# Residual stored tile by tile and attention inputs normalized one tile at a time, in a four-layer pre-norm block

**Profiler page.** The page is one execution under the profiler, slowest core; times in us unless marked ns, Lnnn a source line. Parts: engine busy times, 40 slices in busy tenths (PEclk is TensorE's granted clock), DMA queues, the critical chain, the costliest instruction groups (busy, mean ns, idle before and its releaser), DMA issues.

```text
span 281.2 us, 7377 instructions; the slowest of 8 cores (279.4 to 281.2 us)
## 1 busy us (share of the span) xinstructions
PE 229.7 (82%) x3148; PEld 142.4 (51%) x3148; DVE 217.5 (77%) x463; ACT 139.9 (50%) x207; POOL 148.4 (53%) x138
## 2 busy tenths in 40 slices
PE   0887999808989878799889649989878699999875
PEld 0344683304436554657647326657536465765553
DVE  1794467950999779698989994988989589998842
ACT  1022003081400749849468195549455937856950
POOL 8101056020627264668767553867857357887831
PEclk9998789956988999799999876999995799999999
DMA  7999000000000000000000000000001010110112
GB/s 151 302 342 322 13 5 0 0 0 0 0 0 0 5 0 3 1 3 2 2 0 5 0 0 3 0 5 0 2 2 37 3 37 3 40 40 0 40 40 77
DMA packets 5248, 10.45 MB, mean 37 GB/s; under 512 B 736, under 2 KB 2784, under 8 KB 5216
## 3 DMA queue, kind: packets, MB, share of 16 engines
q1 hardware_dynamic: 5216, 9.98, 11.2%
HBM read 7.88 MB, written 2.10 MB: 35 GB/s over the span
## 4 chain that ended last, share of the span: by engine, by line
PE 33%; ACT 26%; DVE 23%; issue 9%; POOL 4%; DMA 2%; ACTq 0%; SPq 0%; DVEq 0%; POOLq 0%
ACT C L408 9%; ACT V L398 8%; PE pair L269 8%; PE pair L259 6%; PE pair L283 5%; PE pair L216 5%; DVE KT L624 4%; ACT E L388 4%; PE pair L227 4%; ACT XN L359 4%; PE pair L309 3%; DVE total L609 3%; PE pair L299 2%; DMA XR<-xr 2%; DVE bn L647 2%
## 5 line engine op out<-in xcount | busy, mean ns | idle before, releaser
L269 PE MATMUL pair<-wq_sb,XN 128*128 128x512 f32 x128 | 62.2, 631 | 9.8 <-ACT XN L359 8.9
L408 ACT ACTIVATE C<-pair 32x512 f32<-32x512 f32 x64 | 40.5, 633 | 57.8 <-PE pair L283 57.2
L772 POOL TENSOR_TENSOR RA<-RA,RB 128x512 f32<-128x512 f32 x32 | 40.6, 1274 | 24.3 <-DVE RB L597 24.2
L398 ACT ACTIVATE V<-VT 32x512 f32<-32x512 f32 x64 | 40.2, 628 | 10.5 <-DVE VT L616 9.4
L269 PEld LDWEIGHTS pair<-wq_sb,XN 128*128 128x128 f32 x128 | 24.2, 199 | 37.8 <-issue 36.4
L777 POOL TENSOR_TENSOR RA<-RA,peak 128x512 f32<-128x512 f32 x32 | 33.9, 1062 | 17.3 <-DVE peak L605 17.3
L309 PE MATMUL pair<-o_sb,wl_sb 128*128 128x256 f32 x128 | 36.0, 430 | 3.2 <-ACT lin_sb L420 3.2
L359 ACT ACTIVATE XN<-X,norm 128x1024 f32<-128x1024 f32 x12 | 22.3, 1912 | 28.9 <-DVE norm L470 28.9
L609 DVE TENSOR_REDUCE total<-E 128x32 f32<-128x512 f32 x32 | 21.8, 682 | 12.4 <-ACT E L388 12.4
L283 PE MATMUL pair<-V,KT 128*32 128x64 f32 x1024 | 19.9, 232 | 13.8 <-DVE KT L624 13.7
L309 PEld LDWEIGHTS pair<-o_sb,wl_sb 128*128 128x128 f32 x128 | 25.6, 210 | 9.8 <-ACT lin_sb L420 4.2
(11 more groups left out here) (62 smaller groups left out, 323.1 us busy)
## 6 DMA issues: line engine op xcount, KB each, us to landing
XR<-xr SPq DMA_DIRECT2D x8, 306.0 KB, 8.0
X<-x SPq DMA_DIRECT2D x4, 512.0 KB, 12.4
y<-lin_sb SPq DMA_DIRECT2D x7, 256.0 KB, 2.3
wq_sb<-wq SPq DMA_DIRECT2D x2, 768.0 KB, 14.5
w_sb<-w SPq DMA_DIRECT2D x1, 640.0 KB, 8.5
wl_sb<-wl SPq DMA_DIRECT2D x2, 256.0 KB, 14.5
w_sb<-w SPq DMA_DIRECT2D x1, 256.0 KB, 11.6
rope_sb<-rope SPq DMA_DIRECT2D x1, 256.0 KB, 15.3
```

The source lines that it names most:

```text
L269: last = pe.matmul(kv_pair[t.t][:, u * BANK:(u + 1) * BANK], XN[t.batch][:, k, t.j * C + u * P:t.j * C + (u + 1) * P], wq_sb[:, t.layer, k ...
L398: last = act.activation(V4[rows, tb], VT[t.t % 2][rows], ACT.Copy)
L408: last = act.activation(C4[rows, cg].rearrange("p a e b -> p a b e"), CT[rows, :].rearrange("p (s b e) -> p b s e", s=S, b=TB), ACT.Copy, ...
L772: pool.tensor_tensor(ra, ra, RB[w][t.t % 2][:], ALU.add).then_inc(add_done[w], 1)
```

**Old kernel.**

| what | us |
|---|---|
| median of 2 runs (282.8 to 285.42) | 284.11 |
| profiled execution | 283.08 |
| span of its slowest core (eight cores: 279.4 to 281.2) | 281.2 |
| 32-partition transposes of the input norm, lines 490 and 508, 16 of them | 0.24 each |
| TensorE matmul busy | 229.7 (82%) |
| VectorE busy | 217.5 (77%) |
| GpSimd busy | 148.4 (53%) |
| ScalarE busy | 139.9 (50%) |

**Reference program.**

```python
def _gn(v, G=32, eps=1e-05):          # per image, groups of 8 channels, all 1024 tokens
    ...
    return ((g - m) / jnp.sqrt(s + eps)).reshape(v.shape)

# x: (16, 256, 32, 32)
x = x + _L0_conv_ref(_gn(x), ...)     # 3x3 conv, 8 groups of 32 channels, plus bias;
                                      # out.reshape(B, G, gout, L).transpose(0, 1, 3, 2).reshape(B, 256, 32, 32)
x = x + _L1_conv_ref(_gn(x), ...)     # 1x1 conv 256 -> 256, plus bias
x = x + _L2_conv_ref(_gn(x), ...)     # attention layer, as below
x = x + _L3_conv_ref(_gn(x), ...)     # the same with other weights

def _L2_conv_ref(x, w_qkv, w_lin, b_lin, n_heads):   # 16 heads of 16
    xt = jnp.transpose(x.reshape(b, c, n), (0, 2, 1))
    qkv = (xt @ w_qkv.T).reshape(b, n, n_heads, 3 * d_head)
    q, k, v = jnp.split(qkv, 3, axis=-1)
    q = jax.nn.softmax(_rope(q), axis=-1) * scale
    k = jax.nn.softmax(_rope(k), axis=-2)            # over the heads of one token
    context = jnp.einsum('bnhd,bnhe->bnde', k, v)    # per token
    o = jnp.einsum('bnhd,bnde->bnhe', q, context)
    o = jnp.transpose(o, (0, 1, 3, 2)).reshape(b, c, hh, ww)
    return jnp.einsum('bchw,oc->bohw', o, w_lin[:, :, 0, 0]) + b_lin[None, :, None, None]
```

**Patch.**

- X is kept in another column order: within each 16 columns, (j, g) in place of (g, j), so that four tokens of one tile lie side by side. The convolution's weights, the input x and the head order of layer A's query/key/value weights are permuted on the host to match; the residual of layer Bs is put back in natural order by GpSimd, in two operations, and the last tile's X with its bias is prepared ahead.
- Attention inputs are made for one tile at a time. In the loop tile t + 3 is made in step t, except tiles 8 and 12, which are made in steps 6 and 10 beside 9 and 13.
- At the entry the norm of image 0 for attention comes before the convolution norm of image 1, and the input of tile 0 before the rest. The tile with banks of its own is tile 2 instead of tile 1.
- The loads of x, w1, the attention weights and the second layer's weights wait for stages of the computation.
- The input norm trades statistics between two halves of the partitions, with two transposes in place of four (lines 490 and 508).
- The residual add of image 0, second half, goes from GpSimd to VectorE; 8 clock-keeping matmuls instead of 5 are asked for at the entry.

```diff
-EVENTS = [("conv0", 0), ("conv0", 1), ("conv1", 0), ("conv1", 1), (A, 0), (A, 1)]
+EVENTS = [("conv0", 0), ("conv1", 0), ("conv0", 1), ("conv1", 1), (A, 0), (A, 1)]
...
-def input_at(t):
-
-    p3 = tile(t.t - 3)
-    return (A, 1) if t.t == 1 else (Bs, p3.batch) if ends(p3) else None
+def late_input(t):
+
+    return t and t.layer == Bs and t.j == 0
...
         QB, CT, OT, W = banks[2:6]
         SPARE = banks[7]
 
-        kv_pair = [pairs[3 if t.t == 1 else 0] for t in TILES]
...
+        def quads(a):
+
+            return a.rearrange("p (e g j) -> p e g j", g=TB, j=TOK4)
+
+        def natural(a):
+
+            return a.rearrange("p (e j g) -> p e g j", g=TB, j=TOK4)
...
+            sp.wait_ge(x_norm_ready, 1)
             load_x(0)
+            sp.wait_ge(taps_done, 1)
             sp.dma_start(w1_sb[:], w1).then_inc(w1_loaded, 16)
             sp.dma_start(b1_sb[:], b1).then_inc(w1_loaded, 16)
             load_x(1)
+            sp.wait_ge(taps_done, 2)
...
+            sp.wait_ge(kv_done, 1)
...
                             rows = slice(r * CG, (r + 1) * CG)
                             image = XR[b][rows, q, kh:kh + ROWS, kw:kw + WW] if tap < TAPS else ones[rows, :]
...
+                        last.then_inc(taps_done, 1)
                 last.then_inc(conv_done, 1)
...
-            keep_clock(5)
+            keep_clock(8)
...
-                if t.t == 1:
+                if t.t == 2:
                     pe.wait_ge(l1_sum, B * 4)
                 elif t.t:
                     for d in done:
-                        pe.wait_ge(d, 1 if t.t == 2 else t.t)
+                        pe.wait_ge(d, 2 if t.t == 3 else t.t)
...
-                pe.wait_ge(xn_dve, t.t // TOK4 + 1)
+                pe.wait_ge(xn_dve, t.t + 1)
...
-                pe.wait_ge(xn_act, t.t // TOK4 + 1)
+                pe.wait_ge(xn_act, t.t + 1)
...
             def attend(t):
                 if t.t:
                     pe.wait_ge(o_done, t.t)
-                else:
-                    for d in (*rot_done, vt_done):
-                        pe.wait_ge(d, 2)
                 pe.wait_ge(qt_done, t.t + 1)
                 pe.wait_ge(ctx_done, t.t + 1)
...
             def linear(t):
                 if t.t:
                     pe.wait_ge(w_done, t.t)
+                else:
+                    pe.wait_ge(rot_done[Q], 3)
                 pe.wait_ge(o_done, t.t + 1)
...
             for b in range(B):
                 normalize_pieces(b)
-            for b in range(B):
-                pointwise_input(b)
-
-            def attention_input(layer, b):
-
-                if layer == A:
-                    act.wait_ge(l1_done, b * 4 + 4)
-                    e = EV["conv1", b]
+            pointwise_input(0)
+
+            def attention_input(t):
+
+                if t.layer == A:
+                    act.wait_ge(l1_done, t.batch * 4 + 4)
+                    e = EV["conv1", t.batch]
                 else:
-                    act.wait_ge(kv_done, (b + 1) * TOK4)
-                    e = EV[A, b]
+                    act.wait_ge(kv_done, t.t - LAYER + 1)
+                    e = EV[A, t.batch]
                 act.wait_ge(norm_ready, e + 1)
                 for m in range(CH):
-                    last = normalize(e, b, XN[b][:, m, :].rearrange("p (j c) -> p j c", j=TOK4),
-                                     X[:, b, m, :].rearrange("p (c j) -> p j c", j=TOK4), m)
+                    last = normalize(e, t.batch, XN[t.batch][:, m, t.j * C:(t.j + 1) * C].rearrange("p (c g) -> p c g", g=TB),
+                                     X[:, t.batch, m, :].rearrange("p (c j g) -> p j c g", j=TOK4, g=TB)[:, t.j], m)
                 last.then_inc(xn_act, 1)
...
-            attention_input(A, 0)
+            attention_input(TILES[0])
+            pointwise_input(1)
+            for t in TILES[1:TOK4]:
+                attention_input(t)
...
             for t in TILES:
-                n1, p, new = tile(t.t + 1), tile(t.t - 1), input_at(t)
+                n1, n2, n3, p = tile(t.t + 1), tile(t.t + 2), tile(t.t + 3), tile(t.t - 1)
                 spread_context(t)
-                if new and new[0] == Bs:
-                    attention_input(*new)
+                if late_input(n2):
+                    attention_input(n2)
                 if n1:
                     soften(n1)
-                if new and new[0] == A:
-                    attention_input(*new)
+                if n3 and t.t and not late_input(n3):
+                    attention_input(n3)
                 if p:
                     leave_linear(p)
...
-                for r in range(GH):
-                    here, there = (slice(i * SQ, (i + 1) * SQ) for i in (r, (r + 1) % GH))
+                for here, there in swapped:
                     last = dve.transpose(x_folded[here, b, 1, 1:3], x_stats[there, b, 1])
...
-                for r in range(GH):
-                    here, there = (slice(i * SQ, (i + 1) * SQ) for i in (r, (r + 1) % GH))
-                    last = dve.transpose(x_norm[there, b, 1], x_group_norm[here, b].unsqueeze(3).to_broadcast([SQ, 2, TB, 8]))
+                for here, there in swapped:
+                    last = dve.transpose(x_norm[there, b, 1], x_group_norm[here, b].unsqueeze(3).to_broadcast([P // 2, 2, TB, 8]))
...
                 if b:
-                    dve.wait_ge((res_done, res_pool)[m], 1)
+                    dve.wait_ge(res_done, m + 1)
...
-            add_traded(0, 0)
-            conv0_stats(0, 0)
-            conv0_stats(0, 1)
+            for m in range(CH):
+                add_traded(0, m)
+            for m in range(CH):
+                conv0_stats(0, m)
             gn(EV["conv0", 0])
             for m in range(CH):
...
-            def attention_input(layer, b):
-
-                if layer == Bs:
-                    dve.wait_ge(q_done, (b + 1) * TOK4)
-                e = EV["conv1" if layer == A else A, b]
+            def attention_input(t):
+
+                if t.layer == Bs:
+                    dve.wait_ge(q_done, t.t - LAYER + 1)
+                e = EV["conv1" if t.layer == A else A, t.batch]
                 dve.wait_ge(norm_ready, e + 1)
                 for m in range(CH):
-                    for u in range(U):
-
-                        last = dve.tensor_scalar(
-                            XQ[b][:, m, :].rearrange("p (j u g r) -> p u j g r", j=TOK4, u=U, g=TB)[:, u],
-                            X[:, b, m, :].rearrange("p (u r g j) -> p u j g r", j=TOK4, u=U, g=TB)[:, u],
-                            norm[:, e, 0, m:m + 1], norm[:, e, 1, m:m + 1], ALU.mult, ALU.add)
+
+                    last = dve.tensor_scalar(
+                        XQ[t.batch][:, m, t.j * C:(t.j + 1) * C].rearrange("p (u g r) -> p u g r", u=U, g=TB),
+                        X[:, t.batch, m, :].rearrange("p (u r j g) -> p j u g r", j=TOK4, u=U, g=TB)[:, t.j],
+                        norm[:, e, 0, m:m + 1], norm[:, e, 1, m:m + 1], ALU.mult, ALU.add)
                 last.then_inc(xn_dve, 1)
...
-            for q in range(2):
+            for q in range(4):
                 pointwise_sum(0, q)
                 pointwise_stats(0, q)
+            gn_fold(EV["conv1", 0])
             conv0_stats(1, 0)
-            for q in range(2, 4):
-                pointwise_sum(0, q)
-                pointwise_stats(0, q)
+            gn_end(EV["conv1", 0])
+            first, second, third = TILES[0:3]
+            attention_input(first)
             conv0_stats(1, 1)
             gn_fold(EV["conv0", 1])
-            gn_fold(EV["conv1", 0])
+            attention_input(second)
             gn_end(EV["conv0", 1])
-            gn_end(EV["conv1", 0])
-            attention_input(A, 0)
-            first, second, third = TILES[0:3]
+            for t in TILES[2:TOK4]:
+                attention_input(t)
             rotate(first, KEY)
...
-                n1, pp, new = tile(t.t + 1), tile(t.t - 2), input_at(t)
+                n1, n2, n3, pp = tile(t.t + 1), tile(t.t + 2), tile(t.t + 3), tile(t.t - 2)
...
                 transpose_q(t)
-                if new:
-                    attention_input(*new)
+                if late_input(n2):
+                    attention_input(n2)
+                if n3 and t.t and not late_input(n3):
+                    attention_input(n3)
                 if t.t == 0:
...
+            dve.wait_ge(last_x_done, 1)
             for m in range(CH):
-                dve.scalar_tensor_tensor(out=lin_sb[LAST % 2][:, m, :], in0=W[:, m * C:(m + 1) * C],
-                                         scalar=bl_sb[:, t.layer, m:m + 1],
-                                         in1=X[:, t.batch, m, t.j * C:(t.j + 1) * C],
-                                         op0=ALU.add, op1=ALU.add).then_inc(last_out, 1)
+                dve.tensor_tensor(lin_sb[LAST % 2][:, m, :], W[:, m * C:(m + 1) * C], last_x[:, m, :], ALU.add).then_inc(last_out, 1)
...
-            add_traded(0, 1)
             gn(EV["conv0", 0])
             for m in range(CH):
```

(65 more changed lines are left out.)

**Forecast.** The steady loop's chain of waits was taken to run through ScalarE, VectorE and TensorE. Entry 7, boundaries 6 and input norm 0.9, less 2 for the loop, gave 11.9 off the profiled 283.1: about 271 us, range 264 to 278.

**Effect.** Faster: a run takes 6.3% less time than it did.

The kernel after takes 266.27 us (median of 11 runs, 265.67 to 267.43) against 284.5 us before (10 runs): the ratio is 0.9366, 95% interval 0.9344 to 0.9387, or 18.2 us less by the medians. The profiled execution took 266.37 us, with a span of 264.5 us on its slowest core (260.5 to 264.5) in place of 281.2.

The account below looks back on a forecast made before the run.

Parts of the forecast that it names:

- the two kinds of stretch: Entry into attention, where TensorE waits for a normalization, and two layer boundaries, where a whole image is normalized between two tiles.
- The gated loads "stay ahead of their users": Loads made to wait for stages of the computation: claimed to arrive before their users; no time given.
- Entry, 7 us: Entry into attention: image 0's norm and one tile's input come first, keys start 6 us earlier, no slow start 1 more.
- Boundaries, 3 us each: Two layer boundaries: ScalarE needs about 1.2 us before its softmax, VectorE 0.7 before the queries; 6 us saved in all.
- The steady loop, 2 us charged: Twelve tiles carry 0.7 us of VectorE each, mostly fitting its idle: 1.5 us charged, plus 0.5 for GpSimd's split, strided residual.
- The rival named in the prediction: Steady loop: per-tile pieces (0.7 + 1.2) fully on the chain for twelve tiles, 23 us, about 293 us; chance of slower 0.02.
- The input norm, 0.9 us: Input norm before the first convolution: loses four transposes of 0.24 us, saving 0.9 us.
- the add moved at 35 us, nothing: Add moved from GpSimd to VectorE near 35 us: changes nothing, as two adds and four statistics end where they did.

**Why the prediction was right, and where it was not.**

The prediction named the two kinds of stretch, the entry and the boundaries, and said 271 us, 264 to 278; the kernel takes 266.27. The direction held, and the range did, but with some luck: the sum of 11.9 us was 6 too small, because two stretches had no term at all, and nothing in the prediction gave a reason for its lower end. The change takes 18 us, and the main cause is an entry into attention that comes 11.0 us earlier (first key matmul at 52.9 us in place of 63.9, mean over the cores), made of three parts that nearly add up: loads that no longer hold up the first convolution, the order of the norms, and the first tile made alone. Putting each back alone delays that matmul by 3.6, 3.5 and 2.7 us, 9.8 of the 11.0; of the last, about half a microsecond is stops in the second convolution that the cut did not cause.

- **The gated loads "stay ahead of their users".** The gates are waits ahead of the loads of x, of the weights w1, of the attention weights and of the second layer's weights, which hold each back until a stage of the computation. This is the step that failed: it looked at the loads as something to arrive in time, and gave them no term. In the kernel before, TensorE stood still in the first convolution for 1.35 to 2.2 us after 207 recorded matmuls on every core, while the loads held the DMA engines at a mean share of 0.73 and 251 GB/s, and the granted clock fell to 0.50 behind the stop, 0.84 over the stretch, both on the slowest core. The convolution took 15.0 us. With the loads held back it takes 11.0. With the gates taken out of the new kernel the stop comes back at the same matmul and the convolution takes 14.3; with the gates alone added to the old kernel the stop goes and it takes 11.5. The stop is the supply of instructions. TensorE's instructions come in 16 KB packets, one for every 128 recorded matmuls. In the two kernels without gates the packet for the matmuls behind the 207th started 3.9 to 5.0 us after TensorE had done 79, on all 16 cores, while the loads filled the DMA engines (99% of their time between 20.0 and 24.6 us on core 0); in the six kernels with gates it started 0.7 to 2.0 us after it, on all 48 cores, and none of them stopped there. All 45 such stops over 0.3 us in the eight traces, first and second convolution, lie at matmul 207 or a multiple of 128 behind it and end 0.9 to 1.5 us after the end of the packet. The gates do not do away with every stop: they let w1 and the second image's x start in the middle of the first convolution, and 19 of the 48 cores stopped in the second, for 0.3 to 2.9 us. The Trainium skill, Runtime: NRT & Kernel Launch, section Instruction fetch mechanics, says that each sequencer fetches its instructions in blocks through a DMA queue of its own, at a cost that is mostly hidden. The traces agree with the mechanism, by these packets, and here the cost was not hidden: it was up to 2.2 us in the first convolution and, on most cores, the lower clock after it.
- **The gates' other side.** They were not ahead of every user: on the slowest core of the kernel after VectorE waits 2.00 us for bl, the linear layers' bias and the last of the four attention loads that a gate holds back together, before its first pointwise sum. It does not use bl there; it waits for all four at once. On seven of eight cores the load came in time; in the four experiments on this kernel that kept its gates, 13 of 32 cores waited for it, 0.4 to 1.9 us.
- **Entry, 7 us.** Right in mechanism and nearly in size. Without the convolution's 4.0 us and the 0.8 by which it starts earlier, the transposed keys of tile 0 come 7.6 us earlier. ScalarE's two passes for tile 0 take 1.09 us (about 1.2 predicted), and TensorE's first keys start at the full clock, 3.67 us for eight matmuls and not 5.41. Putting the order of norms back costs 4.6 us by those keys, doing all four tiles at once at the entry 2.4 (1.5 on cores where TensorE did not stop).
- **The steps of tiles 0 to 3 had no term.** They are 3.6 us shorter. Before, ScalarE made image 1's whole attention input, 4.42 us, in the step of tile 1, ahead of the copy that frees the linear layer's result. With the loop's inputs made four at a time again, these steps take 3.1 us more. The rows for it were in the chain of waits, ScalarE's XN at 109.69 us, and were not read as a third place like the two boundaries.
- **Boundaries, 3 us each.** They gave 2.3 and 2.2, so the term is off by a quarter or more: in three experiments that left the boundary as it is, the mean over the cores was 15.5 to 16.1 and 15.1 to 15.4 us, a gain of 1.7 to 2.2 and 1.3 to 1.6 against the 17.75 and 16.69 of before. The reason given, that ScalarE's and VectorE's work shrinks, is not borne out: with all four tiles made there again the two boundaries took 15.8 and 15.0 us, no more than in those. What is left is that TensorE waits for one tile's signal; that is argued, as no run put the wait for the whole image back. 3 us and more came only on some cores, where the clock was back in time. In one execution of the new kernel core 0 took 13.93 us and core 6 15.56 for the same step; their windows through it (length; busy time and count of PE, PEld, DVE, ACT, POOL; then granted clock as a share of 2.4 GHz, DMA share, GB/s) are, core 0:

```profile
142.00:144.00 2.00, 1.77 (x64) 1.72 (x64) 1.97 (x4) 0.00 (x0) 1.22 (x1) 0.50 0.00 0
144.00:146.00 2.00, 2.00 (x13) 1.55 (x6) 2.00 (x7) 1.69 (x3) 1.16 (x1) 0.50 0.00 0
146.00:148.00 2.00, 1.88 (x5) 0.98 (x3) 2.00 (x5) 1.96 (x5) 2.00 (x3) 0.50 0.00 0
148.00:150.00 2.00, 0.75 (x3) 0.68 (x4) 2.00 (x6) 1.95 (x4) 0.39 (x1) 0.91 0.00 0
150.00:152.00 2.00, 2.00 (x58) 1.58 (x60) 1.58 (x4) 1.22 (x3) 1.29 (x2) 1.00 0.03 8
```

and core 6:

```profile
147.00:149.00 2.00, 2.00 (x6) 1.55 (x6) 2.00 (x6) 1.95 (x4) 1.49 (x2) 0.50 0.00 0
149.00:151.00 2.00, 0.58 (x3) 0.17 (x1) 2.00 (x4) 1.99 (x4) 2.00 (x2) 0.96 0.00 0
151.00:153.00 2.00, 1.04 (x4) 0.91 (x5) 2.00 (x6) 1.95 (x4) 0.06 (x1) 0.89 0.00 0
153.00:155.00 2.00, 2.00 (x6) 1.18 (x4) 1.26 (x3) 0.57 (x2) 1.61 (x2) 0.50 0.04 8
```

  On core 0 it fell to 0.50 (1.2 GHz) early, within 2.7 us of idle, and was full again for the query matmuls, 1.99 us; on core 6 it fell a second time, after 2.4 us of idle ahead of them, and they took 3.23. The Trainium skill, TensorE: Matmul & The Clock Gate, section HAM oscillation, describes this pattern, a wait between groups of matmuls that leaves the next group at half rate; the traces agree, by these rows.
- **The steady loop, 2 us charged.** Right: the three other stretches are 0.5, 0.7 and 1.1 us longer, 2.3 together. VectorE's idle ahead of the row sums, 12.4 us before, took in most of the passes and is 7.7 now. With the passes taken out of these steps again the stretches gave 2.4 us back. Where a step did grow, the pass (0.96 us, 0.7 predicted) delays the second maximum, and with it GpSimd and ScalarE; a step of the slowest core shows it:

```profile
126.06 0.96 DVE L598 TENSOR_SCALAR TS<-X,norm 128x256 f32<-128x256 f32 x2
...
127.69 1.06 POOL L799 TENSOR_TENSOR RA<-RA,peak 128x512 f32<-128x512 f32 x1 [1.58 <-DVE peak L628]
...
128.78 0.63 ACT L407 ACTIVATE E<-RA 128x512 f32<-128x512 f32 x1 [0.28 <-POOL RA L799]
```

  The rival named in the prediction, the passes on the chain in full for 23 us, did not happen: the whole cost is a tenth of it.
- **The input norm, 0.9 us; the add moved at 35 us, nothing.** Right. From VectorE's first transpose of the statistics to its first normalized piece it was 5.2 us and is 4.3 on every core, and the convolution starts 0.8 us earlier. The adds and statistics of image 0 run without a gap on VectorE, from 27.58 to 34.59 us, 7.0 us, where the same stretch before took 7.0 as well (32.21 to 39.25).

In sum, predicted and measured: entry 7 and 7.6, boundaries 6 and 4.4, input norm 0.9 and 0.8, loop -2 and -2.3, and without a term the convolution's 4.0 and tiles 0 to 3's 3.6.

**What to carry to other kernels.**

Loads that are early enough can still cost time: where TensorE idles with no releaser at the same instruction on every core while the DMA engines are full, look up when the packets of its instruction queue start, hold back the loads that nobody needs yet, and check that no wait for them is wider than its use. Cut a whole-image pass that stands between two engines by its signals first (what this case argues for, without a run of that alone): the first consumer waits for the first piece, and it matters less when the rest is done, unless the rest stands ahead of another engine's short, urgent work. When a change makes one pass smaller everywhere, list every place where the pass occurs in the chain of waits, not the largest two.

**What the runs showed of the hardware that was not expected.**

- A ScalarE pass over 128x256 float32 elements with a stride of four elements takes 841 ns as a mean, and 587 ns where four neighbours lie side by side; a pass of 1024 elements in the kernel before, also with a stride of four, took 2.21 us (4.42 for two), 0.55 per 256. VectorE's pass showed no such difference (504 and 503 ns).
- While a core's own loads ran (239 to 252 GB/s between 16.5 and 32.2 us), its TensorE stopped for 1.35 to 2.2 us inside a dense run of matmuls, on all eight cores; that the loads are the reason is shown by taking the gates out of one kernel and putting them into the other, and that they do it through the supply of instructions by the 16 KB instruction packet, which started 3.9 to 5.0 us after TensorE had done 79 matmuls, and not 0.7 to 2.0.
- All such stops in the convolutions of the eight traces came after 207, 335, 463 or 591 recorded matmuls, 128 apart.
- Cores that execute the same program differ by 4 us in span (260.5 to 264.5), and 2.5 us of that can arise in one step, by when the granted clock falls and returns.
